# Top-1 experts on Trainium2: the pick applied after the second layer on VectorE instead of before the relu on TensorE

**Profile.** One profiled execution on the slowest core, in us unless ns is written; L12 is line 12 of the kernel. 1 busy time (PEld: TensorE's weight loads), 2 busy tenths in 40 slices (PEclk: granted clock), 3 DMA queues, 4 the chain that ended last, 5 costly groups with the idle time before them and its releaser, 6 DMA issues.

```text
span 119.7 us, 2494 instructions; the slowest of 8 cores (119.2 to 119.7 us)
## 1 busy us (share of the span) xinstructions
PE 110.5 (92%) x850; PEld 96.0 (80%) x851; DVE 85.4 (71%) x348; ACT 67.7 (57%) x235; POOL 37.1 (31%) x66
## 2 busy tenths in 40 slices
...
DMA packets 2261, 8.14 MB, mean 68 GB/s; under 512 B 507, under 2 KB 1096, under 8 KB 1864
## 3 DMA queue, kind: packets, MB, share of 16 engines
...
## 4 chain that ended last, share of the span: by engine, by line
PE 68%; DVE 13%; ACT 9%; issue 5%; POOL 3%; POOLq 0%; another core or an unknown queue 0%; ACTq 0%; DVEq 0%
PE psum_S L420 24%; PE psum_O L420 20%; PE psum_T L420 10%; PE psum_T L428 6%; PE psum_X L420 6%; ACT pr L1016 4%; POOL pr L1188 2%; PE psum_X L550 2%; ACT pT L1024 2%; DVE x L1437 2%; DVE mx L1463 1%; DVE th L1567 1%; DVE sc L1571 1%; ACT pr L1008 1%; POOL rstd L1170 1%
## 5 line engine op out<-in xcount | busy, mean ns | idle before, releaser
L1170 POOL TENSOR_TENSOR rstd<-ve,half 128x1 f32<-128x1 f32 x16 | 8.9, 558 | 45.0 <-DVE ve L1403 45.0
L1188 POOL TENSOR_TENSOR pr<-pr,ri 128x308 f32<-128x308 f32 x18 | 12.8, 717 | 24.0 <-DVE ri L1489 23.8
L420 PE MATMUL psum_O<-B,pT 128*128 128x128 f32 (+1 forms) x120 | 15.8, 276 | 0.2 <-ACT pT L1024 0.2
L1463 DVE TENSOR_REDUCE mx<-psum_S 128x4 f32<-128x308 f32 x24 | 11.2, 471 | 6.0 <-PE psum_S L420 5.8
L420 PEld LDWEIGHTS psum_O<-B,pT 128*128 128x128 f32 (+1 forms) x120 | 14.7, 191 | 0.6 <-ACT pT L1024 0.4
L420 PE MATMUL psum_S<-xT,pack_top 128*128 128x128 f32 x120 | 15.1, 277 | 0.0
L420 PEld LDWEIGHTS psum_S<-xT,pack_top 128*128 128x128 f32 x120 | 14.2, 192 | 0.0
L1024 ACT ACTIVATE pT<-psum_T 128x512 f32<-128x512 f32 (+1 forms) x18 | 9.3, 526 | 6.7 <-PE psum_T L428 6.6
L420 PE MATMUL psum_S<-A,xT 128*128 128x308 f32 x32 | 10.5, 434 | 0.4 <-ACT xT L997 0.4
L1016 ACT ACTIVATE pr<-psum_S,mx 128x77 f32<-128x77 f32 x32 | 10.0, 330 | 1.1 <-DVE mx L1463 1.1
L428 PE MATMUL psum_T<-pack_base,pr 128*128 128x128 f32 (+1 forms) x60 | 9.1, 277 | 0.4
...
## 6 DMA issues: line engine op xcount, KB each, us to landing
...
```

What stands on the lines that cost most here:

```text
L420: return pe.matmul(out, stationary, moving, start=start, stop=stop, skip_group_check=True)
L1170: inc(pool.tensor_tensor(rstd[:, t:t + 1], ve[:, t:t + 1], half[:, :], ALU.pow), "rstd_ready")
L1188: inc(pool.tensor_tensor(p, p, inv, ALU.mult), f"normed_{k}_pool")
L1463: last = dve.tensor_reduce(mx[:, t, heads], s, AX.X, ALU.max, negate=True)
```

**Timings so far.**

| | before |
|---|---|
| time, two runs (median) | 121.57 and 123.46 us (122.51 us) |
| the profiled execution | 121.46 us |
| its span on the slowest core | 119.7 us (the others from 119.2) |
| PE busy / PEld busy | 110.5 us (92%) / 96.0 us |
| DVE busy | 85.4 us (71%) |
| ACT busy | 67.7 us (57%) |
| POOL busy | 37.1 us (31%) |
| chain that ended last, by engine | PE 68%, DVE 13%, ACT 9%, issue 5%, POOL 3% |

**Computes.**

```python
h = layer_norm(x)                              # x: (4, 512, 128), float32
p = softmax(h @ Wr + br)                       # 8 experts
e, share = argmax(p), max(p)                   # the pick and its share, a row
y = relu(h @ W1[e] + b1[e]) @ W2[e] + b2[e]    # W1: 128x256, W2: 256x128 an expert
x = x + tanh(g_ffn[0]) * share * y
```

**Change tried.** The products F0.k0 to F0.k3 with the tensors they read (pick_row, ohTb) go. The hidden layer ends in its own bank, and the relu takes it as it is, for every expert. F0.y0 to F0.y3 compute each expert's output into 128 columns of its own in bank T0 or T1, two experts to a bank. VectorE multiplies the one-hot pick by the row's gated share (the tensor share), and F0.add0 to F0.add3 add the two outputs of a bank to x, each scaled by its column of share. The picked expert's b2 stays a product of its own and is added by F0.res. ORDER is written anew from its first line to its last; WARM, the list of products that only keep TensorE going, is as it was. The diff, with ORDER cut to F0 and what surrounds it:

```diff
@@ -72,8 +72,8 @@
     "S1": "a1 b1 f3q1 A0.s1 F1.gu1 A2.s1 A3.s1 F0.h1 F2.g1",
     "S2": "a2 b2 f3q2 A0.s2 A2.s2 F2.gu8 A3.s2 F0.h2",
     "S3": "a3 b3 f3q3 A0.s3 A2.s3 A3.s3 F0.h3 F2.u0",
-    "T0": "k0 bTa bTc k2 k3 w2c w3c w2a w3a A0.pa A0.pc A1.pT F1.hT A2.pa A2.pc A3.pa A3.pc A0.gate F2.u1",
-    "T1": "v0 bTb v2 w2b w3b A0.pb A2.pb F2.sp0 A3.pb A0.up",
+    "T0": "F0.y0 F0.y2 k0 bTa bTc k2 k3 w2c w3c w2a w3a A0.pa A0.pc A1.pT F1.hT A2.pa A2.pc A3.pa A3.pc A0.gate F2.u1",
+    "T1": "F0.y1 F0.y3 v0 bTb v2 w2b w3b A0.pb A2.pb F2.sp0 A3.pb A0.up",
     "O": "F0.out A1.out F1.out F2.out F3.out A0.out A2.out A3.out",
     "X": "cT wmean simnorm w3sim w3mid ctc A0.xT F0.xT F0.logits F0.pickT A1.xT F1.xT A2.xT A2.q F2.xT F2.gate F2.combT A3.xT "
          "F3.xT F3.downT",
@@ -83,61 +83,62 @@
 
 
 ORDER = """
...
-A0.n3:1 A0.pa:1 A0.res:0 A0.pb:1 F0.stats:0 A0.ca:1 d.wq3 A0.out:1 F0.stats:0 A0.cb:1 F0.stats:0 d.wq3 A0.out:1
-F0.rstd:0 A0.oa:1 F0.norm:0 A0.oa:1 A0.pc:1 F0.xT:0 A0.ob:1 A0.cc:1 F0.cxT:0 A0.ob:1 A0.oc:1 ctc F0.h2:0 A0.res:1
-c.ctc d.t1 F0.h1:0 F0.logits:0 v2 F0.h0:0 F0.pick:0 F0.pick:0 F0.h2:0 F0.pick:0 F0.exp:0 F0.pick:0 F0.stats:1 F0.h3:0
-F0.stats:1 F0.stats:1 F0.h1:0 d.sim2 F0.rstd:1 F0.scale:0 F0.pickT:0 F0.h3:0 F0.cpick:0 F0.norm:1 F0.h0:0 d.t1 F0.k2:0
-F0.scale:0 F0.xT:1 F0.k0:0 F0.cxT:1 F0.k1:0 F0.r0:0 F0.k3:0 F0.r1:0 k2 F0.r0:0 F0.logits:1 F0.r1:0 c.v2 F0.out:0 c.k2
-F0.o0:0 F0.pick:1 F0.r2:0 F0.r3:0 g.k2q0 F0.o0:0 c.temp F0.r2:0 F0.pick:1 F0.o1:0 d.t0 g.k2q1 F0.exp:1 F0.o1:0 F0.r3:0
-simnorm F0.o2:0 d.simd g.simn F0.o2:0 F0.o3:0 F0.o3:0 g.k2q2 F0.h0:1 F0.res:0 g.v2q0 F0.h0:1 F0.pick:1 A1.stats:0 d.t2
-g.v2q1 F0.h3:1 d.t0 F0.h1:1 g.v2q2 F0.h3:1 F0.pick:1 d.simn F0.h2:1 g.ident F0.pickT:1 d.t2 F0.h1:1 F0.cpick:1 g.v2q3
-F0.h2:1 F0.k2:1 F0.k1:1 F0.k3:1 F0.r1:1 F0.k0:1 A1.xT:0 w2a F0.r0:1 d.simn A1.stats:0 d.simn F0.r0:1 F0.out:1 d.wq3
-w2a F0.r2:1 d.t0 F0.o0:1 A1.stats:0 A1.cxT:0 F0.r1:1 A1.rstd:0 F0.r2:1 F0.o0:1 F0.r3:1 c.w2a F0.o1:1 d.simn F0.scale:1
-F0.o1:1 d.simn d.t1 A1.s:0 F0.r3:1 F0.o2:1 F0.o2:1 A1.max:0 F0.scale:1 A1.max:0 F0.o3:1 A1.exp:0 F0.o3:1 A1.scale:0
-A1.pT:0 F0.res:1 A1.cpT:0 A1.stats:1 A1.xT:1 w2c A1.stats:1 A1.cxT:1 A1.stats:1 d.t2 A1.s:1 A1.rstd:1 c.w2c A1.scale:0
...
+A0.pa:1 A0.res:0 A0.pb:1 F0.stats:0 A0.ca:1 A0.out:1 F0.stats:0 A0.cb:1 F0.stats:0 d.t1 A0.out:1 F0.rstd:0 d.biases
+A0.pc:1 A0.oa:1 F0.norm:0 d.centre A0.oa:1 d.t1 F0.xT:0 d.t0 A0.ob:1 F0.cxT:0 d.t2 A0.cc:1 A0.ob:1 ctc A0.oc:1 c.ctc
+F0.h1:0 A0.res:1 k2 F0.stats:1 F0.logits:0 c.k2 F0.h0:0 F0.pick:0 F0.pick:0 F0.h0:0 F0.stats:1 d.t0 F0.exp:0 F0.h1:0
+F0.pick:0 F0.r0:0 F0.scale:0 F0.stats:1 F0.h3:0 F0.rstd:1 F0.r0:0 F0.r1:0 F0.h3:0 g.k2q0 F0.pick:0 F0.scale:0 v2
+F0.r1:0 F0.pickT:0 F0.h2:0 c.v2 F0.scale:0 F0.cpick:0 F0.norm:1 F0.y0:0 g.v2q0 d.sim2 d.wq3 F0.h2:0 d.t2 g.v2q1
+F0.y0:0 F0.r3:0 F0.r2:0 F0.xT:1 F0.y1:0 g.v2q2 d.wq3 F0.r2:0 F0.add0:0 F0.r3:0 F0.y1:0 F0.cxT:1 g.v2q3 F0.add0:0
+F0.out:0 F0.logits:1 g.k2q1 F0.add1:0 F0.y2:0 F0.pick:1 d.t0 F0.h1:1 g.k2q2 F0.add1:0 F0.y2:0 d.t1 F0.h1:1 F0.pick:1
+F0.add2:0 F0.y3:0 F0.exp:1 F0.add2:0 F0.y3:0 F0.scale:1 F0.r1:1 F0.h0:1 F0.add3:0 F0.h0:1 F0.pick:1 F0.add3:0 w2a
+F0.pick:1 F0.res:0 F0.scale:1 F0.r1:1 F0.pickT:1 w2a F0.cpick:1 A1.stats:0 F0.r0:1 F0.h2:1 A1.stats:0 F0.scale:1
+A1.stats:0 F0.r0:1 F0.h3:1 c.w2a F0.h3:1 simnorm F0.h2:1 d.simd F0.r3:1 g.simn F0.y0:1 F0.r2:1 F0.r3:1 F0.y0:1 c.temp
+d.t2 A1.xT:0 g.ident F0.y1:1 F0.add0:1 A1.cxT:0 A1.rstd:0 F0.r2:1 F0.y1:1 F0.add0:1 A1.s:0 F0.y2:1 F0.add1:1 F0.add1:1
+F0.y2:1 d.simn F0.y3:1 A1.max:0 F0.add2:1 F0.y3:1 A1.max:0 F0.add2:1 A1.exp:0 F0.out:1 F0.add3:1 A1.pT:0 F0.add3:1
+A1.cpT:0 A1.scale:0 d.simn F0.res:1 A1.stats:1 A1.xT:1 w2c A1.stats:1 A1.cxT:1 A1.scale:0 A1.stats:1 d.simn A1.s:1
...
@@ -148,7 +149,6 @@
 WARM = {(s.split(":")[0], int(s.split(":")[1]) if ":" in s else None): int(n) for s, n in (w.split("=") for w in WARM)}
 
 ADDS_TO = {"A0.oa": "A0.out", "A0.ob": "A0.out", "A0.oc": "A0.out",
-           "F0.o0": "F0.out", "F0.o1": "F0.out", "F0.o2": "F0.out", "F0.o3": "F0.out",
            "A2.ob": "A2.out", "A2.oc": "A2.out", "A3.ob": "A3.out", "A3.oc": "A3.out", "F2.o0": "F2.out", "F2.o1": "F2.out"}
@@ -223,7 +223,7 @@
         ident_b = sb("ident_b", [P, P], BF16)
         ones = sb("ones", [P, P])
         ones_b = sb("ones_b", [P, 2 * P], BF16)
-        pick_row = sb("pick_row", [P, E0, P], BF16)
+        share = sb("share", [P, TILES, E0])
         half = sb("half", [P, 1])
         first_exp = sb("first_exp", [P, 1])
         tg = sb("tg", [P, 8])
@@ -295,7 +295,6 @@
         oh = sb("oh", [P, TILES, P])
         ex = sb("ex", [P, TILES, E0])
         ohT = sb("ohT", [P, TILES, P])
-        ohTb = sb("ohTb", [P, TILES, P], BF16)
         sg = sb("sg", [P, TILES, E2])
         sig = sb("sig", [P, TILES, E2])
         pairs = sb("pairs", [P, TILES, 4, 6])
...
@@ -649,18 +648,8 @@
                     if n == 2:
                         yield
                     c = 4 * j + n
-                    mm(bank.tile[:, n * P:(n + 1) * P], W["w1"][:, c * P:(c + 1) * P], xT[:, t, :],
-                       start=(n == 0), stop=False)
-
-            def f0_mask(j, t):
-
-                drained("F0.pickT", t)
-                if new(s_pick_row, 1):
-                    pe.wait_ge(s_pick_row, 1)
-                bank = banks[FILLS[f"F0.h{j}"]]
-                for n in range(4):
-                    e = (4 * j + n) * P // H0
-                    last = mm(bank.tile[:, n * P:(n + 1) * P], pick_row[:, e, :], ohTb[:, t, :], start=False)
+                    last = mm(bank.tile[:, n * P:(n + 1) * P], W["w1"][:, c * P:(c + 1) * P], xT[:, t, :],
+                              start=(n == 0), stop=(n == 3))
                 filled(last, bank)
 
             def f0_pickT(t):
@@ -675,19 +664,21 @@
                 bank = free("F0.out", t)
                 if new(loaded["top1b"], 16):
                     pe.wait_ge(loaded["top1b"], 16)
-                mm(bank.tile[:, 0:D], ohT[:, t, :], W["b2"], stop=False)
-
-            def f0_down(j, t):
-
-                bank = banks[FILLS["F0.out"]]
+                filled(mm(bank.tile[:, 0:D], ohT[:, t, :], W["b2"]), bank)
+
+            def f0_expert(j, t):
+
                 drained(f"F0.h{j}", t)
+                bank = free(f"F0.y{j}", t)
+                if new(loaded["top1b"], 16):
+                    pe.wait_ge(loaded["top1b"], 16)
                 for c in range(4 * j, 4 * j + 4):
                     if c == 4 * j + 2:
                         yield
-                    last = mm(bank.tile[:, 0:D], hT[:, t, c, :], W["w2"][:, c * D:(c + 1) * D], start=False,
-                              stop=(c == HCH - 1))
-                if c == HCH - 1:
-                    filled(last, bank)
+                    e = (c - 4 * j) // 2
+                    last = mm(bank.tile[:, e * D:(e + 1) * D], hT[:, t, c, :], W["w2"][:, c * D:(c + 1) * D],
+                              start=(c == 4 * j), stop=(c == 4 * j + 3))
+                filled(last, bank)
 
             def a1_scores(t):
...
@@ -1039,8 +1029,7 @@
             def c_f0_pick(t):
 
                 bank = full("F0.pickT", t)
-                act.activation(ohT[:, t, :], bank.tile[:, 0:P], Copy)
-                copied(act.activation(ohTb[:, t, :], bank.tile[:, 0:P], Copy, scale=-MASKED, bias=MASKED), bank)
+                copied(act.activation(ohT[:, t, :], bank.tile[:, 0:P], Copy), bank)
 
             def c_f0_relu(j, t):
...
@@ -1249,7 +1231,8 @@
 
                 return ins.then_inc(bank.drained, 1)
 
-            scaled, scale_done, gate_done, mean_done = [0], {}, {}, {}
+            scaled, scale_done, gate_done, mean_done, share_done = [0], {}, {}, {}, {}
+            x_last = ["A0.out"] * TILES
             tanh_gate = {k: tg[:, GATE[k]:GATE[k] + 1] for k in BLOCKS}
 
             def constants():
@@ -1392,6 +1375,8 @@
                 else:
                     before = BLOCKS[BLOCKS.index(k) - 1]
                     drained(before + ".out", t)
+                    if k == "A1":
+                        x_settled(t)
                 n = link(dve.bn_stats(stat[:, t, :], x[:, t, :]))
                 yield
                 after(n)
@@ -1532,7 +1517,36 @@
             def f0_scale(t):
 
                 drained("F0.logits", t)
-                return inverse_sum("F0", t)
+                yield from inverse_sum("F0", t)
+                yield
+                after(scale_done["F0", t])
+                share_done[t] = link(dve.tensor_scalar(share[:, t, :], oh[:, t, 0:E0], sc[:, t, 3:4], None, ALU.mult))
+
+            def x_settled(t):
+
+                if isinstance(x_last[t], int):
+                    after(x_last[t])
+                else:
+                    drained(x_last[t], t)
+
+            def f0_add(j, t):
+
+                bank = full(f"F0.y{j}", t)
+                after(share_done[t])
+                x_settled(t)
```

(75 more changed lines are left out.)

2 lines of the change are left out of this document (1 added, 1 removed).

**Effect.** New time over old: 1.0155, so slower.

The changed kernel is slower: 123.97 us median (123.27 to 125.62, 11 runs) against 121.82 us (10 runs). The ratio is 1.0155 with a 95% interval of 1.011 to 1.020, about 1.9 us; it leaves disturbed executions out, which is why it is smaller than the quotient of the medians.

The account below looks back on a forecast made before the run. TensorE was taken to set the pace from 34 to 50 us. Removed products (-1.8 us) and late additions (+0.9 us) gave -0.9 us, from between 121.46 and 122.51 us to about 121.0 us, range 119.3 to 123.2.

Parts of the forecast that it names:

- The removed products: 32 bf16 pick products on TensorE's own path in F0, priced at 56 ns each, so 1.8 us saved.
- The additions were to give back 0.9 us: Late VectorE additions in F0, plus a second addition (0.35 us) ending each tile before A1, cost 0.9 us.
- VectorE's room: From 34 to 54 us VectorE has 6.0 us free; 16 additions of 348 ns, 5.6 us, fill it.
- The durations: VectorE work in F0 priced at fixed times: additions like today's 348 ns residual, relus 338 ns.
- The clock: TensorE counted at the full clock from 34 to 50 us, with no term for a change of clock.
- The rival named: VectorE sets F0's end for both tiles, 4 of its 6 us show: 124.7 us; slower by over 2%: 0.16.

**Why the prediction was wrong.**

The prediction was 121.0 us, a gain of 0.9 us. The kernel lost 1.9 us.

The main cause of the loss is one wait. In the changed kernel VectorE comes late to the first two additions of tile 0 in the routed block F0, TensorE stands idle for 1.6 us until they have emptied a PSUM bank, and behind this idle time the granted clock falls from 2.4 to 1.2 GHz on about half of the cores (47 of 96), which costs such a core a further 1.7 us (median span 121.9 against 120.2 us). The metric is the slowest of eight cores, and in each of the 12 executions whose cores were recorded at least one core had fallen. With GpSimd's spreading of attention heads started later and nothing else changed, the wait and the falls were gone and the same kernel took 120.73 us, 0.9892 of the time before. From the measured 1.0155 that is 3.2 us, close to the 1.6 us of the wait and the 1.7 us of the clock together.

Point by point:

- **The removed products were priced at 1.8 us.** Right in kind. With the 32 products left out of the kernel before and nothing added, the gain was 1.4 us (0.7 to 2.2), 1.25 us on the median core; TensorE then had small gaps (15.68 busy of 16 us, after 15.96).
- **The additions were to give back 0.9 us through coming late.** This term was mis-sized: as measured it was 3.3 us, from the gain of 1.4 us without the products to the loss of 1.9 us. It was not a price of the additions, whose size was right (16 at 348 ns). Once the order or GpSimd's start was mended, the median core took 118.55 or 118.5 us with them, against 118.35 us with the products merely left out, so additions and new order together cost 0.15 to 0.2 us. The extra wait behind a tile's last addition is there, 0.8 us where it was 0.3 us, but the two mended versions have it too.
- **VectorE's room was counted as 20 - 13.98 = 6.0 us over a stretch of 20 us, which the additions were to fill to the last gap.** This is the step that failed, and it is why the term above was too small. The sum over the stretch was no problem: part of the ternary rounding had moved ahead of it, and VectorE was busy 17.5 us of the 20. What failed was one place in it. TensorE cannot go on until the first two additions have emptied a bank, and ahead of them the new order has VectorE do 2.1 us of other blocks' work, in the durations that it had there. With these four stages moved behind the additions the wait was gone and the kernel took 120.75 us.
- **The durations were taken as VectorE has them alone.** The trace of the kernel before already had the warning: its rounding took 1.02 and 0.92 us from 43.31 and 44.25 us, where GpSimd was busy, and 0.48 and 0.41 us at its shortest. After, four operations between SBUF operands took 0.64, 0.80, 0.67 and 0.92 us while GpSimd spread heads, and 0.22, 0.33, 0.14 and 0.40 us when it did not, 1.9 us more in one queue. The Trainium skill, page "SBUF — State Buffer", section "Who interferes with whom", says that VectorE and GpSimd share one pair of SBUF ports, that tensor-scalar operations in a two-port mode contend for it, as do operations with two SBUF inputs when GpSimd's own reads SBUF, and that reductions and operations with one SBUF input outside those modes do not. The traces agree, though they do not name the mode: the reduction took 0.26 us and the relu from PSUM 0.59 us whether GpSimd ran or not, and the additions, whose one tensor from SBUF is x, took 0.33 us beside GpSimd and 0.35 us without.
- **The clock was taken as given.** It was 1.00 in every window of F0 before, and the prediction had no term for what a new idle spell of TensorE does to it. With 13 products of ones filling the wait, none of 80 cores fell, at the same lateness of VectorE. That kernel's time fell only from a ratio of 1.0155 to 1.0108, 0.6 us, since some of its cores were late at the full clock, for a reason that stays open. So how the 3.2 us of the slowest core's time divide between wait and clock is not settled; that a fall costs a core 1.6 to 1.7 us rests on the fallen and unfallen cores of the changed kernel.
- **The rival named (VectorE sets the end of F0, 124.7 us)** had the right engine, but not the mechanism: VectorE is not too full, it is late once. That its time came out near the 123.97 us measured is luck.
